# A two-layer graph network: where the destination one-hots are made, and when the rows of a step are opened

## The chip, the cores and the metric

The kernel runs on one core of one Trainium2 chip. The metric is device time in microseconds (us) of a whole execution: 2406.2 us in the median of three runs, 2404.22 to 2410.39. The execution that the profiler recorded took 2411.98 us, of which its span, from the first instruction to the last, is 2410.1 us. Engines are named PE (matrix engine, TensorE), DVE (VectorE), ACT (ScalarE), POOL (GpSimd) and SP (SyncE, which issues most DMAs).

## The reference

Two layers of message passing over one graph of 6250 nodes and 206250 edges (100000 random pairs in both directions and a loop for each node), 48 features per node. Layer 0 computes a message for each edge, from 40 edge attributes and from the features of its destination; layer 1 repeats five times a sum over neighbours.

```
h = relu(layernorm(x))
# layer 0, per edge (src, dst)
gate = silu(edge_attr @ W1.T + b1) @ W2.T + b2 + <emb[z[src]], emb[z[dst]] @ adaptW.T>
msg  = gate * h[dst] * cutoff(dist) * mult[dst]
agg  = segment_sum(msg, src) / segment_sum(mult[dst], src)
x = x + layernorm(h + agg) * gamma + beta
# layer 1
h = relu(layernorm(x));  w = dinv[row] * dinv[col]
for 5 steps:  u = 0.2 * segment_sum(w * u[row], col) + 0.8 * h
x = x + u
```

## The kernel before

Nodes stand in TILES = 49 tiles of 128, edges in chunks of 128, sorted by destination. Gathers and sums are matrix products with one-hot matrices that are made on the chip.

Layer 0 weaves two jobs into one stream, in the same order on every engine (`over_all`):

- A **turn** makes the edge-count matrix of 16 groups of edges. DVE compares (`hot_tile` L1101, `hot_low` L1103) and multiplies (`hot_mult` L1106); PE multiplies one half of the edges into `counts` (16 matmuls, L952), adds `ps_tot` (16, L958) and then does the other half (16, L952); ACT copies each half of `counts` to `full` (L888, two copies a half). PE's second half waits until ACT has emptied the first, and the next turn's first half until ACT has emptied the second.
- A **pair** i is 2048 edges of the message path, worked in four **points** k = 0 to 3, each of which serves several pairs at different stages. Point 0: DVE splits the raw attributes (L1116, L1120), PE moves kept edges together (`move`, L963 to L966), ACT copies `outrow` (L899). Point 1: DVE makes the one-hot `hot` (L1124); PE brings the facts of the edges into `bank_e` (L999), their destinations into `bank_c` (L1003), counts ranks (L976 to L981), reads features with `hot_dst` (L971) and makes the gate (L1016); ACT fills `parts` (L904 to L906). Point 2: PE's first edge product (L1024), ACT's `chosen` (L911). Point 3: DVE's chain L1134 to L1160 and then `hot_dst` (L1163), which compares the destination of each edge with the partition number; ACT's Silu `hid` (L916), `run16` (L919) and two copies to `early` (L923, L924).

A block is 8 turns and 5 pairs (20 points); after turn t come the points m with 8m // 20 == t. So after turn 0 stand points 0, 1, 2 of a pair; after turn 1: 3, 0; turn 2: 1, 2, 3; turn 3: 0, 1; turn 4: 2, 3, 0; turn 5: 1, 2; turn 6: 3, 0, 1; turn 7: 2, 3. There are 20 such blocks: the first and the last written out, the 18 between in a loop of two blocks per iteration, so that there are 8 jumps back, one at the end of every second block. Every engine works its own list strictly in this order. PE's point 1 waits for semaphore `f_run` (ACT has copied `run16` in the point 3 before), for `f_hott` (`hot_dst` is there), `f_ej` and `f_hid`. Attributes of a later pair are loaded by SP once ACT has filled `parts` (`f_fa`).

Layer 1 (`with_matrix`) multiplies by the counts matrix, which by then lies in DRAM: a row of 49 tiles (784 KB) at a time through a ring of 7 buffers. Each of 5 steps has 7 rounds of 7 rows; rows 0 to 3 of a round gather in PSUM bank `ps_u[0]`, rows 4 to 6 in `ps_u[1]`. After a bank's rows ACT copies its low part (`low_sum`, L1487) and DVE makes the next u from it (L1591 to L1601), in `u_hl`, of which there are two, for even and odd steps. Before a step PE waits for `d_u`, which DVE raises when the last round of the step before is worked.

Of the kernel before, what the change touches and what calls it, by code (L numbers as in the profile page):

```python
# [5 lines left out]
F32, I32, F16, BF = mybir.dt.float32, mybir.dt.int32, mybir.dt.float16, mybir.dt.bfloat16  # L6
ALU, ACT, AX = mybir.AluOpType, mybir.ActivationFunctionType, mybir.AxisListType

P = 128
# [46 lines left out]
RING = 7  # L56
# [7 lines left out]
def gnn_kernel(nc, x, src, dst, dist, attr_r, attr_t, mult_n, types, w1t, b1, w2e, emb, emb_t, adapt_t, gamma, beta,  # L64
               edge_pairs, dst_rows, dst_heads, dst_rounds, mult_rows, out):
    ctx = ExitStack()
    with ctx:
        stage = [ctx]

        def sb(name, shape, dt=F32):  # L70
            return stage[0].enter_context(nc.sbuf_tensor(name, shape, dt))
# [4 lines left out]
        def sem(name):  # L76
            return ctx.enter_context(nc.semaphore(name))

        def tiles(ap):
# [89 lines left out]
        d_lo, d_bank = ([sem(f"d_{n}{k}") for k in range(2)] for n in ("lo", "bank"))  # L169
        d_free, d_u, d_dve, d_sq, d_ac, d_chk, d_same, d_ok = (  # L170
            sem("d_" + n) for n in ("free", "u", "dve", "sq", "ac", "chk", "same", "ok"))
        s_fin = sem("s_fin")
# [5 lines left out]
            sem("f_" + n) for n in ("hot", "move", "m16", "ids", "acr", "hott", "feat", "rank", "run", "prod", "posf", "pos", "hmc", "ej"))  # L178
        f_rest, f_low, f_fa, f_ev, f_fact = (sem("f_" + n) for n in ("rest", "low", "fa", "ev", "fact"))
        f_h, f_hid, f_gate, f_m1, f_late, f_zero = (sem("f_" + n) for n in ("h", "hid", "gate", "m1", "late", "zero"))  # L180
# [339 lines left out]
        with ExitStack() as both:  # L520
# [181 lines left out]
            ok2 = sb("ok2", [P, 4])  # L702
            total = sb("total", [P, 1])
            w1s = sb("w1s", [3 * R, H])
            w1rest = sb("w1rest", [3 * R, H])
# [51 lines left out]
            def inside(i, d):  # L757

                return not isinstance(i, int) or 0 <= i + d < PAIRS
# [117 lines left out]
            def _(act):  # L877
# [15 lines left out]
                def point(i, b, k):  # L893
# [13 lines left out]
                    if k == 2 and inside(i, 3):  # L907
# [3 lines left out]
                        nc.scalar.activation(chosen[:, 1 - b, :], bank_a[0:WIDE, :], ACT.Copy).then_inc(f_ev, 1)  # L911
                    if k == 3 and inside(i, 2):
                        act.wait_ge(f_h, i + 3)
                        if not (isinstance(i, int) and i < -1):
                            act.wait_ge(f_gate, i + 2)
                        nc.scalar.activation(hid[0:H, :], ps_h[0:H, :], ACT.Silu, bias=b1s[:]).then_inc(f_hid, 1)  # L916
# [9 lines left out]
                def tile_point(i, k):  # L926
# [7 lines left out]
                    if k == 1:  # L934
                        if 1 <= i:
                            act.wait_ge(g_agg, i)
                            nc.scalar.activation(agg[:, i - 1, :], ps_agg, ACT.Copy).then_inc(g_out, 1)

                act.wait_ge(s_load, 16 * (len(loads) + 5))
                over_all(act, turn, point, tile_point)  # L940
# [133 lines left out]
            def _(dve):  # L1074
# [5 lines left out]
                dve.wait_ge(s_ones, 2)  # L1080
                dve.wait_ge(s_load, 16 * (len(loads) + 5))
                link(V.tensor_copy(w1x[:, 0, :], w1s[:]))
                link(V.tensor_tensor(w1rest[:], w1s[:], w1x[:, 0, :], ALU.subtract))
# [26 lines left out]
                def point(i, b, k):  # L1110
# [15 lines left out]
                    if k == 3:  # L1126
# [18 lines left out]
                        if inside(i, 1):  # L1145
# [14 lines left out]
                            V.tensor_tensor(outrow[:, 1 - b, :, 0:H], ps_gate, early[:, 1 - b, :, 0:H], ALU.mult).then_inc(f_m1, 1)  # L1160
                        if inside(i, 2):
                            dve.wait_ge(f_acr, i + 3)
                            V.tensor_scalar(hot_dst[:], bank_c[:].rearrange("p (c e) -> p c e", c=4), pidx_f[:], None, ALU.is_equal).then_inc(f_hott, 1)  # L1163

# [215 lines left out]
        with ExitStack() as st:  # L1380
# [123 lines left out]
            def _(pe):  # L1504
                def with_matrix():
                    for it in range(STEPS):
                        pe.wait_ge(d_u, it + 1)
                        with pe.Fori(0, ROUNDS) as r:
                            n = r + it * ROUNDS
                            for k, (j0, nj) in enumerate(PARTS):  # L1510
                                pe.wait_ge(d_bank[k], n + 1)
                                for j in range(j0, j0 + nj):
                                    wide = 2 * H + (1 if it == 0 else 0)
                                    pe.wait_ge(d_in[j], n * 16 + 16)
                                    pe.sem_inc(s_mark, 1)
                                    for t in range(TILES):
                                        last = nc.tensor.matmul(ps_u[k][:, j - j0, 0:wide], ring[:, j, t * P:(t + 1) * P],  # L1517
                                                                u_hl[:, it % 2, t, 0:wide], start=(t == 0), stop=(t == TILES - 1))
                                    last.then_inc(d_free, 1)

# [12 lines left out]
                pe.wait_ge(d_chk, 1)  # L1533
                nc.tensor.matmul(ps_same[:], ones1[:], same_d[:], start=True, stop=True).then_inc(d_same, 1)  # L1534
                pe.wait_ge(d_ok, 1)
# [3 lines left out]
            def _(dve):  # L1539
# [28 lines left out]
                def with_matrix():  # L1568
# [37 lines left out]
                    V.tensor_reduce(same_d[:], row[:, :, 0], AX.X, ALU.add).then_inc(d_chk, 1)  # L1606
                    dve.wait_ge(d_same, 1)
                    link(V.tensor_scalar(row2[:, 0, :], ps_same[:], float(NPAD), None, ALU.is_equal))
# [85 lines left out]
```

## Time and profile before

| engine | busy, us | share of the span | instructions |
|---|---|---|---|
| PE | 1749.5 | 73% | 30045 |
| DVE | 1568.3 | 65% | 3183 |
| ACT | 833.0 | 35% | 1964 |
| POOL | 577.6 | 24% | 519 |

Profiled execution 2411.98 us, span 2410.1 us. The woven stage of layer 0 with pairs runs from about 320 to 1440 us, the rest of the counts matrix and the sums per tile to about 1800, layer 1 from 1835.8 (first matmul of L1517) to the end. A busy share is a mean over these stages: what a change is worth in one of them is read from who waits there for whom. In the timelines each line is a run of equal instructions; the number in brackets is the engine's idle time before it and the instruction that ended that wait.

### The profile page before, as it was taken

What the parts mean: (1) busy time and instruction counts of PE and PEld (TensorE: products, weight loads), DVE (VectorE), ACT (ScalarE), POOL (GpSimd) and SP (SyncE); (2) the same over time, 40 slices, a digit from 0 to 9 for tenths busy, and PEclk for the clock granted to TensorE, in tenths of its full rate; (3) what the DMA queues carried; (4) which work ended last, traced back from release to release, by engine and by line L of the source; (5) the groups of instructions that cost most, each with busy time, mean ns of one, the idle gap of its engine ahead of it and who ended that gap; (6) DMA issues with size and microseconds to landing.
All of it is one profiled execution on the core that took longest, in us unless ns stands there. A gap on an engine that the chain in (4) does not pass through costs nothing. (4 is left out here: it accounts for less than half of the span.)

```text
span 2410.1 us, 75586 instructions
## 1 busy us (share of the span) xinstructions
PE 1749.5 (73%) x30045; PEld 1529.7 (63%) x30045; DVE 1568.3 (65%) x3183; ACT 833.0 (35%) x1964; POOL 577.6 (24%) x519
## 2 busy tenths in 40 slices
PE   1302288787877878787878876767535999999996
PEld 1300166666666666666666665666535999999996
DVE  4634988787888878788878967878785222222223
ACT  0113165555555555555555643333321000000000
POOL 2872024343434333343334440000000000000000
PEclk9999988888888788788788965565657999999998
DMA  7991022222223222222223213332316999899996
GB/s 217 389 209 44 19 79 93 85 86 91 84 86 113 85 91 92 85 93 85 83 85 93 94 71 114 110 101 91 109 46 246 364 339 375 335 376 342 346 361 206
DMA packets 150818, 386.49 MB, mean 160 GB/s; under 512 B 63773, under 2 KB 65341, under 8 KB 150317
## 3 DMA queue, kind: packets, MB, share of 16 engines
q1 hardware_dynamic: 133716, 345.96, 41.8%
q0 software_dynamic: 16848, 36.97, 4.6%
q8 instruction: 181, 2.97, 0.5%
q14 instruction: 73, 0.60, 0.1%
HBM read 280.67 MB, written 102.19 MB: 159 GB/s over the span
## 5 line engine op out<-in xcount | busy, mean ns | idle before, releaser
L852 POOL DMA_INDIRECT by_tile<-outrow,sidx x404 | 446.7, 1106 | 786.7 <-ACT outrow L899 501.8
L1517 PE MATMUL ps_u<-u_hl,ring 128*128 128x96 f16 (+1 forms) x12005 | 540.3, 208 | 71.2 <-DVEq L1578 57.1
L1517 PEld LDWEIGHTS ps_u<-u_hl,ring 128*128 128x128 fp8e4 x12005 | 538.9, 98 | 72.6 <-issue 72.6
L888 ACT ACTIVATE full<-counts 128x392 fp8e4<-128x392 f32 x800 | 354.3, 495 | 649.1 <-PE counts L952 634.0
L952 PE MATMUL counts<-hot_tile,hot_low 64*128 64x49 f16 x6400 | 276.2, 195 | 270.9 <-DVE hot_mult L1106 229.0
L952 PEld LDWEIGHTS counts<-hot_tile,hot_low 64*128 64x128 f16 x6400 | 231.9, 102 | 363.1 <-issue 208.5
L1103 DVE TENSOR_TENSOR hot_low<-cols,e_low 128x2048 f16<-128x2048 f16 x200 | 243.8, 1219 | 0.0
L958 PE MATMUL ps_tot<-hot_mult,hot_low 128*128 128x98 f16 x3200 | 224.8, 234 | 0.0
L1591 DVE TENSOR_TENSOR t_sb<-ps_u,low_sum 128x192 f32<-128x192 f32 x70 | 23.2, 331 | 294.7 <-ACT low_sum L1487 294.7
L1106 DVE TENSOR_TENSOR hot_mult<-hot_tile,e_mult 128x784 f16<-128x784 f16 x400 | 207.4, 560 | 0.0
L1487 ACT ACTIVATE low_sum<-ps_u 128x192 f32<-128x192 f32 x70 | 21.8, 312 | 533.2 <-PE ps_u L1517 533.2
L958 PEld LDWEIGHTS ps_tot<-hot_mult,hot_low 128*128 128x128 f16 x3200 | 189.6, 112 | 10.1
L965 PEld LDWEIGHTS bank_a<-win 128*126 128x126 bf16 x1616 | 140.1, 166 | 12.1 <-issue 6.7
L965 PE MATMUL bank_a<-win 128*126 128x128 bf16 x1616 | 139.3, 251 | 0.0
L1016 PE MATMUL bank_b<-w2s,hid 49*128 49x48 f32 x808 | 126.5, 303 | 0.0
L1101 DVE TENSOR_TENSOR hot_tile<-cols,e_tile 128x784 f16<-128x784 f16 x200 | 111.9, 559 | 20.0 <-issue 19.4
L1124 DVE TENSOR_TENSOR win<-cols_b,place 128x2048 bf16<-128x2048 bf16 x101 | 123.1, 1219 | 0.0
L1016 PEld LDWEIGHTS bank_b<-w2s,hid 49*128 49x128 f32 x808 | 113.2, 214 | 7.5
L607 PE MATMUL rank<-keep,below 128*128 128x202 f16 x8 | 4.3, 535 | 128.2 <-DVE keep L649 128.2
L1024 PE MATMUL bank_d<-chosen,w1x 120*48 120x512 bf16 x303 | 95.2, 428 | 0.0
L1134 DVE CAST moved<-bank_e 128x12 f16<-128x12 f32 x101 | 16.9, 168 | 116.1 <-PE bank_e L981 116.1
L1116 DVE TENSOR_TENSOR win<-win 128x640 f32<-128x640 f32 x101 | 82.6, 818 | 9.1 <-DMA win<-in_attr_r 7.0
(287 smaller groups left out, 2541.2 us busy)
## 6 DMA issues: line engine op xcount, KB each, us to landing
ring<-counts_d SPq DMA_DIRECT2D x245, 784.0 KB, 5.9
counts_d<-full SPq DMA_DIRECT2D x50, 784.0 KB, 4.8
win<-in_attr_r SPq DMA_DIRECT2D x101, 320.0 KB, 3.1
by_tile<-zrows SPq DMA_DIRECT2D x14, 1848.0 KB, 19.4
win<-by_tile SPq DMA_DIRECT2D x98, 264.0 KB, 2.9
by_tile<-outrow,sidx POOLq DMA_INDIRECT x404
dwin<-by_dst SPq DMA_DIRECT2D x101, 60.0 KB
by_dst<-drow SPq DMA_DIRECT2D x1, 2940.0 KB, 21.0
```

Source lines behind the costliest of these rows:

```text
L852: pool.indirect_dma_start(by_tile[c // 2][:, :], bass.IndirectOffsetOnAxis(ap=sidx[:, b, c:c + 1], axis=0), outrow[:, b, c, :], None).then ...
L888: last = nc.scalar.activation(full[:, slot, h, :, w0:w0 + 8], counts[:, i, 0:8 * TILES].rearrange("p (w t) -> p t w", w=8), ACT.Copy, scal ...
L952: last = nc.tensor.matmul(counts[:, w // 8, (w % 8) * TILES:(w % 8 + 1) * TILES], hot_low[edges, t % 2, w // 2, :, w % 2], hot_tile[edges, ...
L958: nc.tensor.matmul(ps_tot, hot_low[:, t % 2, w // 2, :, w % 2], hot_mult[:, t % 2, w // 2, :, :, w % 2], start=False, stop=False)
L965: nc.tensor.matmul(bank_a[0:WIDE, BANDS[k]:BANDS[k] + ROOM], parts[:, b, k, :], here[:, k // 2, :, k % 2], start=False, stop=False)
L1016: last = nc.tensor.matmul(ps_gate[:, c, :], hid[:, c * P:(c + 1) * P], w2s[:], start=True, stop=True)
L1024: last = nc.tensor.matmul(ps_h[0:H, :], w1x[:, h, :], chosen[0:3 * R, b, :], start=(h == 0), stop=(h == 2))
L1101: V.tensor_tensor(hot_tile[:, t % 2], columns(half, TILES), pairs(e_tile[:, bass.ds(col, WPT)], half, TILES), ALU.is_equal).then_inc(c_key, 1)
L1103: V.tensor_tensor(hot_low[:, t % 2], columns(half, P), pairs(e_low[:, bass.ds(col, WPT)], half, P), ALU.is_equal)
L1106: last = V.tensor_tensor(hot_mult[:, t % 2, :, k], hot_tile[:, t % 2], pairs(e_mult[k][:, bass.ds(col, WPT)], half, TILES), ALU.mult)
L1124: V.tensor_tensor(hot[:, b], cols_b[:].unsqueeze(1).to_broadcast([P, BATCH, ROOM, 2]), pairs(flat[:, bass.ds((i + 4) * (2 * BATCH), 2 * BA ...
L1517: last = nc.tensor.matmul(ps_u[k][:, j - j0, 0:wide], ring[:, j, t * P:(t + 1) * P], u_hl[:, it % 2, t, 0:wide], start=(t == 0), stop=(t = ...
```

## The change

Two parts, and a reused semaphore. In layer 0 `hot_dst` is no longer made by DVE in one compare at the end of point 3, but by ACT in two activations at the head of its point 3: Square of (destination - partition number) into a new tile `apart`, and Relu of (1 - `apart`), which is 1 where they are equal and 0 elsewhere, since both are whole numbers. Between the two ACT waits for its own semaphore `f_apart`. In layer 1, before steps 1 to 4, PE opens row 0 and row 4 of the step's first round: 42 of the 49 products of each, those that use tiles of u which the last round of the step before does not write. Only then it waits for `d_u` and does the remaining 7 of each in their turn. The first round of these steps is therefore written out ahead of the loop.

```diff
@@ scalar, point 3
                     if k == 3 and inside(i, 2):
+                        act.wait_ge(f_acr, i + 3)
+                        if not (isinstance(i, int) and i < -1):
+                            act.wait_ge(f_feat, i + 2)
+                        nc.scalar.activation(apart[:], bank_c[:], ACT.Square, bias=neg_p[:]).then_inc(f_apart, 1)
+                        act.wait_ge(f_apart, i + 3)
+                        nc.scalar.activation(hot_dst[:].rearrange("p c e -> p (c e)"), apart[:], ACT.Relu, bias=onesf[:, 0:1], scale=-1.0).then_inc(f_hott, 1)
                         act.wait_ge(f_h, i + 3)
@@ vector, set-up
+                link(V.tensor_scalar(neg_p[:], pidx_f[:], -1.0, None, ALU.mult))
@@ vector, point 3, after outrow
-                        if inside(i, 2):
-                            dve.wait_ge(f_acr, i + 3)
-                            V.tensor_scalar(hot_dst[:], bank_c[:].rearrange("p (c e) -> p c e", c=4), pidx_f[:], None, ALU.is_equal).then_inc(f_hott, 1)
@@ tensor, layer 1
+                    def begin(it, n, k, j0):
+                        pe.wait_ge(d_bank[k], n + 1)
+                        pe.wait_ge(d_in[j0], n * 16 + 16)
+                        products(it, n, j0, j0, k, 0, TILES - RING)
...
                     for it in range(STEPS):
-                        pe.wait_ge(d_u, it + 1)
-                        with pe.Fori(0, ROUNDS) as r:
...
+                        if it == 0:
+                            pe.wait_ge(d_u, 1)
+                        else:
+                            pe.wait_ge(d_dve, (it * ROUNDS - 1) * 10)
+                            for k, (j0, nj) in enumerate(PARTS):
+                                begin(it, it * ROUNDS, k, j0)
+                            pe.wait_ge(d_u, it + 1)
+                            for k, (j0, nj) in enumerate(PARTS):
+                                row_group(it, it * ROUNDS, k, j0, nj, True)
+                        with pe.Fori(1 if it else 0, ROUNDS) as r:
+                            for k, (j0, nj) in enumerate(PARTS):
+                                row_group(it, r + it * ROUNDS, k, j0, nj, False)
```

The order on the engines, at the places that matter. First ACT, in the loop of layer 0, after turn 6 (the two copies `full` of that turn's second half come just ahead). Before:

```order
L916 ACTIVATE hid<-bank_d,b1s 48x512 [waits f_gate,f_h]
L919 ACTIVATE run<-bank_e 128x100 [waits f_prod]
L923 ACTIVATE early<-bank_b 128x4x32 [waits f_late,f_m1]
L924 ACTIVATE early<-moved 128x4
L898 ISA [waits f_ej]
L899 ACTIVATE outrow<-early 128x4x81 [waits f_put1,f_put0]
```

The same place after the change (lines are numbered by the changed kernel):

```order
L918 ACTIVATE apart<-bank_c,neg_p 128x512 [waits f_feat,f_acr]
L920 ACTIVATE hot_dst<-apart,onesf 128x512 [waits f_apart]
L924 ACTIVATE hid<-bank_d,b1s 48x512 [waits f_gate,f_h]
L927 ACTIVATE run<-bank_e 128x100 [waits f_prod]
L931 ACTIVATE early<-bank_b 128x4x32 [waits f_late,f_m1]
L932 ACTIVATE early<-moved 128x4
```

Two activations stand ahead of `hid` and `run16`; everything behind them is as it was. The same holds for each of the five points 3 of a block. No table load of ACT is added in the loop.

PE at the border of two steps in layer 1, before (the rows of the border between steps 0 and 1, and the first row that follows):

```order
L1508 COMPARE_AND_BRANCH
L1508 UNCONDITIONAL_BRANCH [waits d_u]
L1508 ISA
L1514 ISA [waits d_bank0]
L1517 MATMUL ps_u<-u_hl,ring 128x96 [waits d_in0]
L1517 MATMUL ps_u<-u_hl,ring 128x96 x48
```

The same border after the change:

```order
L1545 COMPARE_AND_BRANCH
L1516 MATMUL ps_u<-u_hl,ring 128x96 [waits d_in0,d_bank0,d_dve]
L1516 MATMUL ps_u<-u_hl,ring 128x96 x41
L1516 MATMUL ps_u<-u_hl,ring 128x96 [waits d_in4,d_bank1]
L1516 MATMUL ps_u<-u_hl,ring 128x96 x41
L1516 MATMUL ps_u<-u_hl,ring 128x96 [waits d_u]
L1516 MATMUL ps_u<-u_hl,ring 128x96 x6
```

The wait for `d_u` has moved behind 84 matmuls.

## Rows read from the trace of the kernel before

**Rows 1.** Waits from 380 to 1440 us: in total, times, longest

```profile
DVE moved L1134 <- PE bank_e L981: 111.3, 52, 3.6
...
PE bank_e L999 <- issue: 5.7, 19, 0.3
```

**Rows 2.** Groups by line and form, 380 to 1500 us: busy, mean ns

```profile
L1163 DVE TENSOR_SCALAR hot_dst<-bank_c,pidx_f 128x512 bf16<-128x512 f32 x94 | 69.7, 742 | 0.0
...
L916 ACT ACTIVATE hid<-bank_d,b1s 48x512 f32<-48x512 f32 x94 | 63.7, 677 | 42.2 <-PE bank_d L1024 42.2
...
L911 ACT ACTIVATE chosen<-bank_a 126x512 bf16<-126x512 f32 x93 | 55.7, 599 | 0.7
```

**Rows 3.** Timeline of ACT after turn 6 of a block: start, length, what

```profile
828.96 0.67 ACT L916 ACTIVATE hid<-bank_d,b1s 48x512 f32<-48x512 f32 x1
829.53 0.24 ACT L919 ACTIVATE run<-bank_e 128x100 f16<-128x100 f32 x1
...
830.21 0.48 ACT L899 ACTIVATE outrow<-early 128x324 f32<-128x324 f32 x1 [0.17 <-ACT early L924]
```

**Rows 4.** Timeline of PE in the same place: point 1, then turn 7

```profile
829.87 0.24 PE L999 MATMUL bank_e<-ident_b,chosen 126*128 126x6 bf16 x4 [0.30 <-issue]
...
832.07 0.59 PE L952 MATMUL counts<-hot_tile,hot_low 64*128 64x49 f16 x16
```

**Rows 5.** Timeline at a jump back: DVE's first of turn 0, then PE's

```profile
890.95 0.57 DVE L1101 TENSOR_TENSOR hot_tile<-cols,e_tile 128x784 f16<-128x784 f16 x1 [2.40 <-issue]
...
893.74 0.84 PE L952 MATMUL counts<-hot_tile,hot_low 64*128 64x49 f16 x16 [4.26 <-DVE hot_mult L1106]
```

**Rows 6.** ACT's wait before `full` of turns 0, 5 and 2

```profile
725.06 0.89 ACT L888 ACTIVATE full<-counts 128x392 fp8e4<-128x392 f32 x2 [0.79 <-PE counts L952]
...
821.28 0.89 ACT L888 ACTIVATE full<-counts 128x392 fp8e4<-128x392 f32 x2 [1.27 <-PE counts L952]
...
851.54 0.89 ACT L888 ACTIVATE full<-counts 128x392 fp8e4<-128x392 f32 x2 [0.87 <-PE counts L952]
```

**Rows 7.** PE's first `counts` of turn 0 in two blocks without a jump

```profile
724.35 0.59 PE L952 MATMUL counts<-hot_tile,hot_low 64*128 64x49 f16 x16 [1.76 <-DVE hot_mult L1106]
...
836.85 0.84 PE L952 MATMUL counts<-hot_tile,hot_low 64*128 64x49 f16 x16 [1.77 <-DVE hot_mult L1106]
```

**Rows 8.** PE, point 1 after turn 2: its first and the next point's first

```profile
853.02 0.26 PE L999 MATMUL bank_e<-ident_b,chosen 126*128 126x6 bf16 x4
...
856.99 1.47 PE L1024 MATMUL bank_d<-chosen,w1x 120*48 120x512 bf16 x3
```

**Rows 9.** DVE in point 3 after turn 2, PE's first of turn 3

```profile
745.47 0.74 DVE L1163 TENSOR_SCALAR hot_dst<-bank_c,pidx_f 128x512 bf16<-128x512 f32 x1
746.12 0.56 DVE L1101 TENSOR_TENSOR hot_tile<-cols,e_tile 128x784 f16<-128x784 f16 x1
...
748.90 0.84 PE L952 MATMUL counts<-hot_tile,hot_low 64*128 64x49 f16 x16 [2.74 <-DVE hot_mult L1106]
```

**Rows 10.** DVE, point 0 after turn 1 in a block without a jump

```profile
733.18 0.83 DVE L1116 TENSOR_TENSOR win<-win 128x640 f32<-128x640 f32 x1 [1.25 <-DMA win<-in_attr_r]
```

**Rows 11.** Layer 1, PE's first run of matmuls in step 1

```profile
1949.44 15.74 PE L1517 MATMUL ps_u<-u_hl,ring 128*128 128x96 f16 x325 [3.60 <-DVEq L1603]
```

**Rows 12.** A stretch: PE, PEld, DVE, ACT, POOL busy, granted clock, DMA share, GB/s

```profile
1949.40:1952.80 3.40, 3.36 (x47) 3.39 (x48) 0.00 (x0) 0.00 (x0) 0.00 (x0) 0.56 0.34 138
```

**Rows 13.** ACT's copy after a round's last row, steps 0, 1, 1, 4, 4

```profile
1945.88 0.29 ACT L1487 ACTIVATE low_sum<-ps_u 128x144 f32<-128x144 f32 x1 [6.29 <-PE ps_u L1517]
...
2041.06 0.29 ACT L1487 ACTIVATE low_sum<-ps_u 128x144 f32<-128x144 f32 x1 [6.10 <-PE ps_u L1517]
...
2056.08 0.29 ACT L1487 ACTIVATE low_sum<-ps_u 128x144 f32<-128x144 f32 x1 [6.10 <-PE ps_u L1517]
...
2374.99 0.29 ACT L1487 ACTIVATE low_sum<-ps_u 128x144 f32<-128x144 f32 x1 [6.10 <-PE ps_u L1517]
...
2390.21 0.29 ACT L1487 ACTIVATE low_sum<-ps_u 128x144 f32<-128x144 f32 x1 [6.10 <-PE ps_u L1517]
```

More of the change, by code:

```diff
@@ L169, in gnn_kernel @@
         d_lo, d_bank = ([sem(f"d_{n}{k}") for k in range(2)] for n in ("lo", "bank"))
-        d_free, d_u, d_dve, d_sq, d_ac, d_chk, d_same, d_ok = (
-            sem("d_" + n) for n in ("free", "u", "dve", "sq", "ac", "chk", "same", "ok"))
+        d_free, d_u, d_dve, d_sq, d_ac, d_chk, d_ok = (
+            sem("d_" + n) for n in ("free", "u", "dve", "sq", "ac", "chk", "ok"))
         s_fin = sem("s_fin")
@@ L178, in gnn_kernel @@
             sem("f_" + n) for n in ("hot", "move", "m16", "ids", "acr", "hott", "feat", "rank", "run", "prod", "posf", "pos", "hmc", "ej"))
-        f_rest, f_low, f_fa, f_ev, f_fact = (sem("f_" + n) for n in ("rest", "low", "fa", "ev", "fact"))
+        f_rest, f_low, f_fa, f_ev, f_fact, f_apart = (sem("f_" + n) for n in ("rest", "low", "fa", "ev", "fact", "apart"))
         f_h, f_hid, f_gate, f_m1, f_late, f_zero = (sem("f_" + n) for n in ("h", "hid", "gate", "m1", "late", "zero"))
@@ L703, in gnn_kernel @@
             total = sb("total", [P, 1])
+            neg_p = sb("neg_p", [P, 1])
+            apart = sb("apart", [P, 4 * P], BF)
             w1s = sb("w1s", [3 * R, H])
@@ L937, in tile_point @@
                             nc.scalar.activation(agg[:, i - 1, :], ps_agg, ACT.Copy).then_inc(g_out, 1)
+                act.wait_ge(c_dve, 1)
                 act.wait_ge(s_load, 16 * (len(loads) + 5))
@@ L1505, in with_matrix, with products @@
                 def with_matrix():
+                    def products(it, n, j, j0, k, t0, t1):
+                        wide = 2 * H + (1 if it == 0 else 0)
+                        for t in range(t0, t1):
+                            last = nc.tensor.matmul(ps_u[k][:, j - j0, 0:wide], ring[:, j, t * P:(t + 1) * P],
+                                                    u_hl[:, it % 2, t, 0:wide], start=(t == 0), stop=(t == TILES - 1))
+                        return last
+                    def begin(it, n, k, j0):
+                        pe.wait_ge(d_bank[k], n + 1)
+                        pe.wait_ge(d_in[j0], n * 16 + 16)
+                        products(it, n, j0, j0, k, 0, TILES - RING)
@@ new lines, in row_group @@
+                    def row_group(it, n, k, j0, nj, begun):
+                        if not begun:
+                            pe.wait_ge(d_bank[k], n + 1)
+                        for j in range(j0, j0 + nj):
+                            first = TILES - RING if begun and j == j0 else 0
+                            if not first:
+                                pe.wait_ge(d_in[j], n * 16 + 16)
+                                pe.sem_inc(s_mark, 1)
+                            products(it, n, j, j0, k, first, TILES).then_inc(d_free, 1)
@@ L1506, in with_matrix @@
                     for it in range(STEPS):
-                        pe.wait_ge(d_u, it + 1)
-                        with pe.Fori(0, ROUNDS) as r:
-                            n = r + it * ROUNDS
+                        if it == 0:
+                            pe.wait_ge(d_u, 1)
+                        else:
+                            pe.wait_ge(d_dve, (it * ROUNDS - 1) * 10)
                             for k, (j0, nj) in enumerate(PARTS):
[L1511 to L1519, printed above, removed]
+                                begin(it, it * ROUNDS, k, j0)
+                            pe.wait_ge(d_u, it + 1)
+                            for k, (j0, nj) in enumerate(PARTS):
+                                row_group(it, it * ROUNDS, k, j0, nj, True)
@@ L1533, in _ @@
                 pe.wait_ge(d_chk, 1)
-                nc.tensor.matmul(ps_same[:], ones1[:], same_d[:], start=True, stop=True).then_inc(d_same, 1)
+                nc.tensor.matmul(ps_same[:], ones1[:], same_d[:], start=True, stop=True).then_inc(c_sum, 1)
                 pe.wait_ge(d_ok, 1)
@@ L1606, in with_matrix @@
                     V.tensor_reduce(same_d[:], row[:, :, 0], AX.X, ALU.add).then_inc(d_chk, 1)
-                    dve.wait_ge(d_same, 1)
+                    dve.wait_ge(c_sum, 3)
                     link(V.tensor_scalar(row2[:, 0, :], ps_same[:], float(NPAD), None, ALU.is_equal))
```

## The prediction, made before the changed kernel was run

> **What bounds the kernel now.** I read the engine table first, then the waits by stage, then the timelines of a few blocks. The table says that nothing is saturated over the whole, so only chains can be worth something. In the stage with the pairs two lists lean on each other: DVE waits 111 us for PE's ranks (`moved` behind `bank_e`) [rows 1], PE waits for DVE's `hot_mult` before most turns [rows 5, 7, 9]. Followed backwards from such a wait, the chain runs over long unbroken stretches of DVE, and all five `hot_dst` of a block lie in them. That is the case for the change. The case against it is in ACT's list, which is 35% busy but stands in series with PE twice in every turn. In layer 1 the whole chain is PE, with a hole before each of steps 1 to 4 [rows 11].
>
> **What the two activations cost on ACT.** No row shows Square or Relu over 512 columns here. `hid` is the nearest: 512 columns, one activation with a bias read per partition, 0.677 us, and the next activation starts 0.57 us after it (829.53 - 828.96) [rows 2, 3]. `chosen` has 512 columns without such a bias and takes 0.599 us, its successor starting 0.48 later; that is the lower end [rows 2]. Both new ones have the bias, so I take the value of `hid`. Between them ACT waits for its own result, which costs 0.17 us where it does so now (`outrow` behind `early`) [rows 3]. So: 0.68 + 0.17 + 0.57 = 1.42 us a point, at least 0.60 + 0.17 + 0.48 = 1.25. An upper end is the longer pair of 0.74 and 0.17 and 0.74, 1.65, if nothing overlaps behind them (0.742 is the DVE compare over the same 512 columns) [rows 2].
>
> The bias is what the row of `hid` adds to that of `chosen`: 78 ns. The Trainium skill, "ScalarE: Activation LUTs", section "What ACT_TABLE_LOAD costs", states about 280 ns plus 0.833 ns an element for an activation with a per-partition bias and about 93 ns for the bias itself; this trace has 677 where it gives 706. By the page a pair would be an estimated 1.49 us and the sum for layer 0 one to two us more; the trace's value is used.
>
> **Where they lie on the path: layer 0, 20 blocks.** A block's five points 3 follow turns 1, 2, 4, 6 and 7. They differ.
>
> - After turn 6 point 1 of the next pair follows at once. PE's point 1 needs `run16`, which ACT copies behind `hid`. PE already waits there, 0.30 us, in all 19 blocks of the window [rows 1, 4]: `run16` ends at 829.77, PE goes on at 829.87. Square and Relu stand ahead of `hid`, so PE's point 1, turn 7 behind it and DVE's next point 3 all move by the full pair: +1.42 us. This is a new stall, and DVE's saving can't help it, since DVE is not what is late.
> - After turn 7, no jump: ACT now waits 0.79 us before turn 0's `full` [rows 6], PE 1.76 for DVE [rows 7]. ACT becomes the late one by 1.42 - 0.79 = +0.63.
> - After turn 4: ACT has 1.27 us of wait [rows 6]: +0.15, the DVE saving lying under it.
> - After turn 1: ACT has 0.87 us [rows 6], so +0.55 where DVE has just been prompt. In the blocks without a jump DVE's next work waits for the attributes' DMA anyway (1.25 us) [rows 10] and ACT has more room there: 0.
> - After turn 2: ACT waits for PE's first edge product before `hid`, and the pair fits in that wait. Here DVE does decide: PE waits 2.74 us for its `hot_mult` [rows 9], and without `hot_dst` (0.65 us from its start to that of its successor, 746.12 - 745.47) [rows 9] it comes earlier: -0.65.
>
> DVE's other four savings, up to 4 x 0.65 = 2.6 us a block, go into waits for ACT, PE or the DMA. At a jump DVE needs 2.40 us to come back and PE waits 4.26 [rows 5]; the +1.42 of turn 6 is absorbed there. ACT's own jump isn't seen (its wait hides it), so a jump block costs between 0 and +1; I take 0.
>
> Sum without the clock: 12 blocks without a jump at 1.42 + 0.63 - 0.65 = 1.40 make +16.8; 8 with one at 0.55 - 0.65 = -0.1 make -0.8; turn 4, 20 x 0.15 = +3. Together +19.
>
> **The clock.** PE's new wait in point 1 after turn 6 is 0.30 + 1.42 = 1.72 us, as long as the waits before turn 0: after 1.77 us (836.85) the 16 matmuls took 0.84 us, after 1.76 us (724.35) 0.59, that is 1.2 and 2.4 GHz [rows 7]. It fell in three of the eight such blocks between jumps that I read this way. A point 1 at 1.2 GHz lasts 856.99 - 853.02 = 3.97 us [rows 8] against 832.07 - 829.87 = 2.20 at 2.4 [rows 4]: +1.77. 20 x 3/8 x 1.77 = 13, of which jumps swallow a third: +9. Layer 0 is then **+28 us**. The setup's extra instruction (`neg_p`) is a fraction of a us.
>
> The Trainium skill, "TensorE: Matmul & The Clock Gate", section "A second HAM failure mode: psum-queue depth-cycling", says that short idle moments of PE between groups of matmuls make its clock swing between the two levels. It speaks against this change; the rows here show both outcomes after equal waits. If it held at each new wait, the slow rival below would be the forecast.
>
> **Layer 1.** The fourth border ends with the last round of step 4: from the last row of step 0 to that of step 4 it is 2390.21 - 1945.88 = 444.33 us [rows 13]. A round takes 2056.08 - 2041.06 = 15.02 in steps 1 to 3 and 2390.21 - 2374.99 = 15.22 in step 4 [rows 13]. 21 x 15.02 + 7 x 15.22 = 421.96, so the four borders cost 22.4 us: the hole of 3.6 us [rows 11] and a lower clock behind it (0.56 of full speed on average in the 3.4 us that follow) [rows 12]. The 84 opened matmuls take 84 x 15.02 / 343 = 3.68 us, as long as the hole, so PE finds `d_u` raised when it needs it. They are no extra work. What is late next: row 0 is freed 3.68 + 7 products after the border, so SP's next load starts later than at full pace, but not later than now, where PE stands still as long. I leave 0.5 us a border for waits: **-20.4 us**. Lower bound of the gain: the hole closes by half because the code behind the loop is read late (DVE's jump of 2.40 us is the nearest row [rows 5]) and the clock dips, 22.4 - 4 x (2.4 + 1.2) = 8; upper bound 22.4.
>
> **Sum.** 28 - 20.4 = +7.6 on the profiled 2411.98, 2419.6. That execution lies 5.8 over the median of the runs; on the median it is 2413.8, and I say **2413 us**.
>
> **Rivals.**
> - *Slow clock everywhere* (slower). One mechanism: PE's 1.72 us of idleness in point 1 after turn 6 drops the clock in every block. It decides from the point where such a wait is followed by 0.84 us for 16 `counts` matmuls in over two thirds of the blocks. 20 x 1.77 = 35 instead of 9: 2439 us. For it: the block at 836.85; against it: the one at 724.35 [rows 7].
> - *Cheap pair, steady clock* (faster). 1.25 us a pair and no new dips: blocks without a jump 1.25 + 0.46 - 0.65 = 1.06, 12.7; with one 0.38 - 0.65, -2.2; turn 4: 0. Layer 0 +10.5, in all -10: 2396 us. For it: `chosen` at 0.599; waits of 1.76 without a dip.
> - *DVE is the path* (faster). All of 5 x 0.65 x 20 = 65 us comes back: 2406 - 65 - 20 = 2321. For it: five `hot_dst` in the chain. Against: PE's 0.30 us for `run16` and ACT's waits of 0.79 to 1.27, all shorter than the pair.
> - *The opening stalls* (slower). Only 8 us of layer 1 come back: 2426.
>
> **How the numbers follow.** Forecast 0.36 (its own range 2402 to 2426), slow clock 0.17, cheap pair 0.25, DVE the path 0.05, stalled opening 0.17. A measurement of this kernel tells 0.3%, 7 us, from no change: faster below 2399, slower above 2413.5. Faster: 0.05, 0.2 of the cheap pair and 0.04 of the forecast, 0.29. Same: 0.05 of the cheap pair, 0.16 of the forecast, 0.05 of the others, 0.26. Slower: 0.45. For eight in ten I take 2388 to 2438: it leaves out DVE as the path and half of the slow clock.
>
> **What the changed profile would show.** Right: Square and Relu near 0.68 us each with 0.17 between; PE waiting about 1.7 us ahead of L999's successor in point 1 after turn 6, in every block; turn 2 to turn 3 shorter by 0.65; before turn 0 and turn 2 PE's second half of `counts` waiting for ACT; PE's wait for `d_u` gone and the clock full over the borders of layer 1, 105 to 107 us from border to border. Wrong: if PE's wait in point 1 stays at 0.3, ACT's pair is hidden and the DVE saving counts; if the matmuls of layer 1 still show holes or a round above 15.3 us, the opening or the row loads are the error; if `hot_mult` is still what PE waits for before turns 0 and 5, ACT was not late.

## The result and the profile after

The changed kernel takes 2439.5 us (median of 4 runs, 2435.31 to 2444.43), the one before 2406.5: ratio 1.0133, 95% interval 1.0111 to 1.0155. It is slower, by 33 us where 7 were forecast, and 1.5 us outside the range. The profiled execution took 2435.31 us (span 2433.6).

The engine line of the page, busy us, share of the span and instructions:

```profile
PE 1775.5 (73%) x30045; PEld 1546.9 (64%) x30045; DVE 1508.4 (62%) x3083; ACT 959.1 (39%) x2166; POOL 585.6 (24%) x519
```

The waits from 380 to 1440 us (total, times, longest) that answer to [rows 1]; first two lines of the kernel before that [rows 1] leave out, then the changed kernel:

```profile
PE counts L952 <- DVE hot_mult L1106: 147.7, 74, 5.1
...
PE counts L952 <- ACT full L888: 25.8, 116, 1.2
```

```profile
DVE moved L1144 <- PE bank_e L990: 170.5, 90, 5.1
PE counts L961 <- DVE hot_mult L1116: 90.2, 44, 6.0
PE counts L961 <- ACT full L890: 68.7, 114, 3.6
PE bank_e L1008 <- issue: 31.3, 19, 1.7
```

DVE lost 60 us of work (1568.3 before) and waits 59 us longer for PE's ranks (111.3 before). PE waits 57 us less for DVE, but 43 us more for ACT's `full`. ACT gained 126 us of work. PE's wait at the head of point 1 grew from 5.7 to 31.3 us over the same 19 blocks.

The pair in the groups from 380 to 1500 us (busy us, mean ns, idle before), against [rows 2]:

```profile
L920 ACT ACTIVATE hot_dst<-apart,onesf 128x512 bf16<-128x512 bf16 x95 | 68.6, 722 | 3.1
...
L918 ACT ACTIVATE apart<-bank_c,neg_p 128x512 bf16<-128x512 f32 x94 | 65.5, 697 | 0.0
```

And in ACT's timeline after turn 6 (start, length, what), against [rows 3]:

```profile
905.43 0.69 ACT L918 ACTIVATE apart<-bank_c,neg_p 128x512 bf16<-128x512 f32 x1
906.15 0.72 ACT L920 ACTIVATE hot_dst<-apart,onesf 128x512 bf16<-128x512 bf16 x1
906.78 0.67 ACT L924 ACTIVATE hid<-bank_d,b1s 48x512 f32<-48x512 f32 x1
907.35 0.23 ACT L927 ACTIVATE run<-bank_e 128x100 f16<-128x100 f32 x1
```

`hid` starts 906.78 - 905.43 = 1.35 us after the Square. PE in the same place (against [rows 4]):

```profile
905.65 0.38 PE L975 MATMUL bank_a<-zero_b 128*126 128x512 bf16 x1
907.68 0.24 PE L1008 MATMUL bank_e<-ident_b,chosen 126*128 126x6 bf16 x4 [1.65 <-issue]
...
908.95 1.59 PE L1025 MATMUL bank_b<-w2s,hid 49*128 49x48 f32 x8
910.34 0.86 PE L961 MATMUL counts<-hot_tile,hot_low 64*128 64x49 f16 x16
```

The wait is 1.65 us, 0.30 + 1.35, and ends where `run16` ends (907.35 + 0.23). Later in the same point the clock is at 1.2 GHz: the eight gate matmuls take 1.59 us (1.09 at 2.4 GHz) and 16 of `counts` 0.86 (0.59).

To see the sum I took from PE's timeline, block by block, the start of the second half of `counts` of every turn. Blocks are numbered from 0. Means over blocks 2 to 19, the last column over 2 to 18, in us (a jump back lies at the end of eight of them; 7>0 is the way over a block's end):

| | 7>0, no jump | 7>0, jump | 1>2 after a jump | 2>3 after a jump / else | 4>5 | 6>7 | block |
|---|---|---|---|---|---|---|---|
| before | 4.99 | 7.78 | 5.04 | 10.82 / 10.88 | 5.91 | 6.25 | 56.21 |
| after | 5.46 | 9.01 | 5.39 | 9.62 / 9.02 | 5.88 | 8.5 | 58.08 |

The 1.23 us that the border with a jump gained are in part given back: 0>1 behind a jump went from 9.90 to 9.06. In part this is a stop of PE two matmuls into that turn's second half, 0.9 to 1.7 us in all eight jump blocks before (shown under "The clock" below). In six of the eight it is gone after the change, where PE stands still two matmuls earlier, waiting for ACT.

At the jump a second engine has become late. ACT's timeline of after:

```profile
917.00 0.20 ACT L932 ACTIVATE early<-moved 128x4 f32<-128x4 f16 x1
920.09 0.89 ACT L890 ACTIVATE full<-counts 128x392 fp8e4<-128x392 f32 x2 [2.89 <-issue]
```

And PE's (against [rows 5]):

```profile
916.88 0.84 PE L961 MATMUL counts<-hot_tile,hot_low 64*128 64x49 f16 x16 [2.07 <-DVE hot_mult L1116]
917.66 1.49 PE L967 MATMUL ps_tot<-hot_mult,hot_low 128*128 128x98 f16 x16
921.03 1.03 PE L961 MATMUL counts<-hot_tile,hot_low 64*128 64x49 f16 x16 [1.88 <-ACT full L890]
```

`counts` lay ready for ACT from 917.7 on, but ACT starts at 920.09, after 2.89 us that end with its own issue: its way over the jump, hidden before under its wait for PE. It comes to the jump later by the pair, and PE stands 1.88 us for it.

Layer 1, ACT's timeline: the last `low_sum` of step 0 and of step 4 (against [rows 13]):

```profile
1987.68 0.29 ACT L1494 ACTIVATE low_sum<-ps_u 128x144 f32<-128x144 f32 x1 [6.29 <-PE ps_u L1516]
...
2413.73 0.29 ACT L1494 ACTIVATE low_sum<-ps_u 128x144 f32<-128x144 f32 x1 [6.10 <-PE ps_u L1516]
```

And what is left of the hole in PE's timeline of step 1 (against [rows 11]):

```profile
1990.38 0.82 PE L1516 MATMUL ps_u<-u_hl,ring 128*128 128x96 f16 x15 [0.91 <-DMA ring<-counts_d]
```

2413.73 - 1987.68 = 426.05 us, 18.3 less than before. (Layer 1 begins 41.3 us later than before in these two traces. The 20 blocks last 42.4 us longer, but began 4.6 us earlier, and what lies between them and layer 1 adds the remaining 3.5. The profiled execution of before lay 6 us above its median and this one 4 below, so medians tell of 10 us more.)

### The profile page after: what moved, and what is told of

Same layout as the page of the kernel before. It is cut to its first block and busy times, and to the rows that moved or that the text cites. A ratio compares the mean times of both kernels' runs of the same rounds, so it can differ in the third digit from the quotient of the medians.

```text
span 2433.6 us, 75773 instructions
## 1 busy us (share of the span) xinstructions
PE 1775.5 (73%) x30045; PEld 1546.9 (64%) x30045; DVE 1508.4 (62%) x3083; ACT 959.1 (39%) x2166; POOL 585.6 (24%) x519
## 5 line engine op out<-in xcount | busy, mean ns | idle before, releaser
L854 POOL DMA_INDIRECT by_tile<-outrow,sidx x404 | 455.6, 1128 | 823.9 <-ACT outrow L901 592.6
L1516 PE MATMUL ps_u<-u_hl,ring 128*128 128x96 f16 (+1 forms) x12005 | 532.5, 207 | 60.8 <-DVEq L1606 56.7
L1516 PEld LDWEIGHTS ps_u<-u_hl,ring 128*128 128x128 fp8e4 x12005 | 531.3, 98 | 62.0 <-issue 61.7
L961 PE MATMUL counts<-hot_tile,hot_low 64*128 64x49 f16 x6400 | 287.2, 199 | 254.5 <-DVE hot_mult L1116 172.7
L961 PEld LDWEIGHTS counts<-hot_tile,hot_low 64*128 64x128 f16 x6400 | 244.8, 105 | 350.1 <-issue 142.8
L967 PE MATMUL ps_tot<-hot_mult,hot_low 128*128 128x98 f16 x3200 | 236.5, 241 | 0.0
L967 PEld LDWEIGHTS ps_tot<-hot_mult,hot_low 128*128 128x128 f16 x3200 | 200.2, 117 | 10.5
L1033 PE MATMUL bank_d<-chosen,w1x 120*48 120x512 bf16 x303 | 103.6, 460 | 0.0
```

The lines of the kernel that those rows point to most:

```text
L854: pool.indirect_dma_start(by_tile[c // 2][:, :], bass.IndirectOffsetOnAxis(ap=sidx[:, b, c:c + 1], axis=0), outrow[:, b, c, :], None).then ...
L961: last = nc.tensor.matmul(counts[:, w // 8, (w % 8) * TILES:(w % 8 + 1) * TILES], hot_low[edges, t % 2, w // 2, :, w % 2], hot_tile[edges, ...
L967: nc.tensor.matmul(ps_tot, hot_low[:, t % 2, w // 2, :, w % 2], hot_mult[:, t % 2, w // 2, :, :, w % 2], start=False, stop=False)
L1033: last = nc.tensor.matmul(ps_h[0:H, :], w1x[:, h, :], chosen[0:3 * R, b, :], start=(h == 0), stop=(h == 2))
```

## The experiments

Each is timed against the kernel before on its own chip (medians 2406.0, 2409.0, 2407.7 and 2408.8 us in the four groups). "Changed" is the changed kernel. A ratio is to the group's own kernel before. Differences in us are between medians, of different groups too; since these groups' own medians differ by 3 us, and by the ratios e7 is 24 us below e1 (18 by medians) and e11 22 below e7 (27 by medians), such a difference can be some 5 us off.

**The two halves.** One kernel has only the early rows of layer 1, the other only the pair on ScalarE.

```diff
  e1: at point 3, ACT: - Square, - Relu;  DVE: + tensor_scalar(hot_dst, bank_c, pidx_f, is_equal)
  e2: with_matrix() as before the change
```

> Only the second half of the change: rows 0 and 4 opened early at the borders of layer 1; hot_dst stays on VectorE. Theory (the halves add up, layer 1 gave 18.3 us by ScalarE's copies after a round's last row, 444.3 against 426.1 us over four steps): 2388 us, layer 0 as before. Rival (the opening only works because layer 0 left the engines in another state, or costs something at the entry): 2395 us or more.

Measured: 2391.7 us, ratio 0.9938 (0.9912 to 0.9963).

> Only the first half of the change: hot_dst by Square and Relu on ScalarE; layer 1 as before. Theory (the halves add up): 2458 us, 52 us over the kernel before or less by the scatter of a run, at least 2448; a block of eight turns near 57.9 us instead of 55.9. Rival (layer 0's loss depends on the other half): under 2440 us.

Measured: 2451.9 us, 1.0197 (1.0161 to 1.0233). -14.3 and +45.9 us add up to +32, the change's +33: the halves don't touch each other beyond the noise. e1 fell between its two expectations. Layer 1 gave 14.3 us (9 to 21 by the interval) of the 20.4 forecast, and all of the loss, and most of the error (46 us for 28), is in layer 0.

**The place of the pair.** The pair at point 2, one turn earlier on ACT wherever points 2 and 3 lie in different turns.

```diff
-                    if k == 3 and inside(i, 2):
+                    if k == 2 and inside(i, 2):     # behind chosen; hid stays at point 3
                         act.wait_ge(f_acr, i + 3)
```

> Both halves, but ScalarE makes hot_dst at the end of its point 2, behind chosen, instead of at the head of point 3. The points 2 follow turns 0, 2, 4, 5 and 7, so nothing new stands ahead of run16 after turn 6. Theory (the wait of PE for run16 after turn 6 and the clock that falls behind it are the loss): from turn 6 to turn 7 again 6.25 us, with a small cost after turn 5 (0.80 us of ScalarE's wait against 1.35 us: +0.55) and after turn 7; layer 0 within 10 us of before, 2385 to 2400 us in all. Rival (ScalarE's 1.35 us a point cost the same wherever they stand, because ScalarE is in series with PE in each turn): 2430 us or more.

Measured: 2394.4 us, 0.996 (0.994 to 0.9979). PE's wait after turn 6 is back at what it was:

```profile
884.44 0.24 PE L1009 MATMUL bank_e<-ident_b,chosen 126*128 126x6 bf16 x4 [0.29 <-issue]
```

6>7 is 6.25 us again at 2.4 GHz, and 5>6, where the pair stands now, grew only from 5.26 to 5.67. The same work in another place costs 45 us less. What cost was the place.

**What lies behind the stall.** `run16` ahead of the Square (e9), then also the two copies into `early` (e12); in both PE's write of `bank_c` waits for the Square, not for the Relu, so they change that wait as well as the order.

```diff
  e9  at point 3: + run16, Square, Relu, Silu, - run16, early, early
  e12 at point 3: + run16, + early, + early, Square, Relu, Silu
-                                pe.wait_ge(f_hott, i + 2)
+                                pe.wait_ge(f_apart, i + 2)
```

> The changed kernel with one step moved: at point 3 ScalarE writes run16 first, then Square, Relu, Silu; and PE's broadcast into bank_c waits for the Square (its last reader) and no longer for the Relu. Theory (behind turn 6 PE waits for run16 alone, 1.65 us, since it stands behind the pair): PE's first wait there disappears; the features and the gate, 0.7 and 1.3 us later, then wait 0.2 to 0.5 us each for the Relu and the Silu, so turn 6 takes 6.5 to 7.0 us and not 8.6, the clock stays at 2.4 GHz there, and 20 x 1.8 = 36 us go: 2403 (2395 to 2412). Rival (PE would wait for hot_dst or hid as long, or what is saved behind turn 6 is lost in turns 0 to 2 as in e8): 2425 to 2440.

Measured: 2416.8 us, 1.0048 (1.0025 to 1.0071): 22 us less than changed, not 36. PE's timeline of e9 after turn 6:

```profile
891.92 0.39 PE L1013 MATMUL bank_c<-chosen,ident_b 126*128 126x512 bf16 x1 [0.20 <-ACT apart L921]
...
893.59 0.59 PE L981 MATMUL bank_b<-dwin,hot_dst 128*128 128x80 bf16 x12 [0.85 <-ACT early L933]
```

And ACT's:

```profile
891.90 0.72 ACT L923 ACTIVATE hot_dst<-apart,onesf 128x512 bf16<-128x512 bf16 x1
...
893.25 0.20 ACT L933 ACTIVATE early<-moved 128x4 f32<-128x4 f16 x1
```

The first wait is gone. The features then wait 0.85 us, and not for the Relu, which ended at 892.6: they overwrite the bank that `early` is copied from, and start 0.14 us behind that copy. A second waiter stood behind the first.

> As e9_run16_first, and the two copies into early stand ahead of the Square too (order at point 3: run16, early, early, Square, Relu, Silu). e9 showed PE's features starting at 893.59 us, 0.14 us behind the end of the second copy (893.25 + 0.20), not behind the Relu (891.90 + 0.72). Theory (behind turn 6 PE waits in turn for run16 and for early, and both stood behind the pair): the features come 0.5 us sooner than in e9, turn 6 takes 6.5 to 6.8 us (7.16 at full clock in e9, 8.6 in the changed kernel) and no longer ends at 1.2 GHz; 20 x 0.6 to 1.0 us less than e9's 2416.8: 2397 to 2405. Rival (the Silu for the gate takes over the wait in full, or the copies, which wait for VectorE's outrow, hold the Square up behind turn 2): turn 6 at 7.1 us, 2412 to 2420.

Measured: 2396.2 us, 0.9951 (0.9934 to 0.9968), 0.8 us below the range. 6>7 takes 6.7 to 6.8 us. What is left of the waits, in PE's timeline of e12:

```profile
883.09 0.39 PE L1012 MATMUL bank_c<-chosen,ident_b 126*128 126x512 bf16 x1 [0.47 <-ACT apart L926]
...
884.03 0.59 PE L980 MATMUL bank_b<-dwin,hot_dst 128*128 128x80 bf16 x12
```

So the stall was three waits of one engine on ACT's list at point 3, and the pair stood ahead of them all. Reordering that list, with PE's wait moved to the Square, takes 43 us off the changed kernel. The share of the moved wait was not measured by itself.

**What DVE's relief is worth.** No one-hots at all (e5), and DVE's compare kept beside a Square and a Relu on spare tiles (e6).

```diff
  e5: - Square, - Relu, - every wait for f_hott;  + V.memset(hot_dst[:], 0.0) at the start
  e6: DVE: + tensor_scalar(hot_dst, ...);  ACT: - wait f_feat, Square apart <- hot_idle, Relu hot_idle <- apart
```

> The destination one-hots are not made at all, neither on VectorE nor on ScalarE: hot_dst is set once to zero, and nothing waits for it (the features and so the output are not the reference's). The early rows of layer 1 stay. Against e1_rows_only (2391.7 us, where VectorE compares at every point) this shows what VectorE gains by losing 0.65 us at each of 95 points when nobody pays for it. Theory (VectorE's relief counts only where VectorE sets the next half's start, after turn 2 and at the jump; elsewhere PE has its own work in front): 1.0 to 2.0 us a block, so 2352 to 2372 us. Rival 1 (relief is worth nothing anywhere): 2388 to 2392. Rival 2 (VectorE is the path at all points): 95 x 0.65 = 62 us less, 2330. The wait of PE after turn 6 is 0.3 us and the clock stays at 2.4 GHz there by the theory, since no pair stands ahead of run16.

Measured: 2366.0 us, 25.7 below e1. Within the range of the first theory; 7>0 without a jump falls to 3.9 us, 1>2 behind a jump to 4.40, 4>5 to 5.38. But in the nine blocks 2 to 18 with no jump ahead of them 1>2 rises to 10.4 us on average (6.3 before). DVE waits there for the attributes of a later pair and PE for DVE; the lines are DVE's, PE's and DVE's sum from 380 to 1440 us (7.0 us before):

```profile
720.64 0.89 DVE L1117 TENSOR_TENSOR win<-win 128x640 f32<-128x640 f32 x1 [3.98 <-DMA win<-in_attr_r]
```

```profile
725.09 0.84 PE L955 MATMUL counts<-hot_tile,hot_low 64*128 64x49 f16 x16 [5.62 <-DVE hot_mult L1107]
```

```profile
DVE win L1117 <- DMA win<-in_attr_r: 40.9, 10, 4.7
```

So part of what the relief could bring is held back by this load.

> The changed kernel, where VectorE keeps its compare (and makes hot_dst), and ScalarE still runs a Square and a Relu of the same size at the head of point 3, behind the same wait, on spare tiles: the price of the pair without VectorE's relief. Theory (the pair ahead of run16 costs what it costs on ScalarE, and VectorE's relief gave 1 to 2 us a block back): 20 to 40 us above the changed kernel, 2458 to 2478 us, with PE's wait ahead of point 1 after turn 6 at 1.6 us as in the changed kernel and the clock at 1.2 GHz behind it in nearly every block. Rival (the relief was worth nothing in the changed kernel): 2436 to 2443, as changed.

Measured: 2456.5 us, 1.0205 (1.0182 to 1.0227), 17 above changed and 1.5 below the range. PE's wait at point 1, 380 to 1440 us:

```profile
PE bank_e L1007 <- issue: 30.2, 18, 1.7
```

The expectation on the clock did not come. Behind waits as long as in changed it fell in 9 of blocks 1 to 19 and held in 10, where 6>7 is 7.62 us. PE in e6, a block where it held and the next one, where it fell:

```profile
1030.28 0.24 PE L1007 MATMUL bank_e<-ident_b,chosen 126*128 126x6 bf16 x4 [1.67 <-issue]
...
1032.48 0.59 PE L960 MATMUL counts<-hot_tile,hot_low 64*128 64x49 f16 x16
...
1091.04 0.24 PE L1007 MATMUL bank_e<-ident_b,chosen 126*128 126x6 bf16 x4 [1.68 <-issue]
...
1093.53 0.86 PE L960 MATMUL counts<-hot_tile,hot_low 64*128 64x49 f16 x16
```

The mean granted clock says the same of every execution: 0.837 to 0.845 of full speed in e6's five, 0.827 to 0.829 in changed's four. Why it held more often is open.

DVE's 62 us (95 x 0.65) are worth 17 us with the pair in place and 26 when nobody pays; the pair costs 65 us (e6 - e1). It trades 65 for 17. Both are net of a clock that fell less often in e6: had it fallen after turn 6 in every block, an estimated 10 x 0.9 = 9 us more (0.9 as found with e4 below) would be on either side.

**The pair where DVE is late.** ACT makes the one-hots only at the point 3 after turn 2, DVE at the other four.

```diff
+ place_of[:] = [b, j]                       # ahead of every point
+ ACT: if place_of[1] == 1: Square, Relu
+ DVE: if inside(i, 2) and place_of[1] != 1: tensor_scalar(hot_dst, ...)
```

> The pair runs on ScalarE only at the points (1,3), which stand behind turn 2, one in five; at the other four VectorE compares as before. The early rows of layer 1 stay. Theory (the pair hurts behind turns 6 and 7 and in front of 2, where PE waits for what ScalarE makes; behind turn 2 VectorE is late and PE idles for it anyway): 0.65 to 1.3 us less a block than e1_rows_only (2391.7), so 2366 to 2379 us, below both kernels. Rival (the pair costs wherever it stands, or VectorE's relief there is swallowed by the jump and the clock): 2390 to 2400.

Measured: 2373.4 us, 0.984 (0.9816 to 0.9864), 18.3 us below e1 and faster than both kernels. ACT's timeline of e7 at that point:

```profile
1066.28 0.69 ACT L923 ACTIVATE apart<-bank_c,neg_p 128x512 bf16<-128x512 f32 x1
...
1068.49 0.20 ACT L937 ACTIVATE early<-moved 128x4 f32<-128x4 f16 x1
1069.99 0.89 ACT L894 ACTIVATE full<-counts 128x392 fp8e4<-128x392 f32 x2 [1.30 <-PE counts L966]
```

And PE's:

```profile
1069.27 0.60 PE L966 MATMUL counts<-hot_tile,hot_low 64*128 64x49 f16 x16 [2.73 <-DVE hot_mult L1121]
```

ACT still has 1.30 us to spare behind its list, and PE waits for DVE: here the trade is sound.

> e7_pair_after_turn2 with run16 ahead of the Square or the Silu at every point 3. Theory (the 0.30 us that PE waits behind turn 6 in the kernel before is already for run16, behind the Silu): turn 6 takes 5.95 instead of 6.25 us, 20 x 0.3 = 6 us less than e7's 2373.4: 2367 (2361 to 2371). Rival (the 0.30 us is PE's own issue, no wait): 6.25 us stays, 2371 to 2376.

Measured: 2370.4 us, 0.9852 (0.982 to 0.9883), the same as e7 within the intervals, which can't tell the two expectations apart. Neither theory's number for 6>7 came: 6.19 us. The 0.3 us before point 1 did go, but turn 7 then waits 0.22 us for DVE.

**The clock.** While PE waits for `run16` it multiplies zeros: 24 matmuls of 98 columns (e4), or 6 of 512 into `bank_c` (e8).

```diff
+ PE, behind move() after turn 6:  for _ in range(24): matmul(ps_tot, zero16, ones16[:, 0:98])      # e4
+                                  wait f_apart; for _ in range(6): matmul(bank_c, zero_b, 512 columns)   # e8
```

> The changed kernel with 24 matmuls more on PE in each block, between point 0 and point 1 after turn 6, where PE otherwise idles 1.65 us. Their weights are zeros and they add nothing to ps_tot. They last about 1.4 us. Theory (a good part of the loss is the clock, which falls behind this idle time in every block): the clock stays at 2.4 GHz after turn 6, from turn 6 to turn 7 falls from 8.6 to about 7.7 us, and 20 to 30 us come back: 2410 to 2420 us. Rival (the fall of the clock is incidental, the wait itself is the cost): 2435 to 2445 us.

Measured: 2432.0 us, 1.0119 (1.0083 to 1.0156). PE in e4 after turn 6, then in turn 0 behind the jump:

```profile
897.01 1.20 PE L1080 MATMUL ps_tot<-ones,zero 128*128 128x98 f16 x24
898.83 0.24 PE L1010 MATMUL bank_e<-ident_b,chosen 126*128 126x6 bf16 x4 [0.61 <-issue]
...
907.70 0.59 PE L963 MATMUL counts<-hot_tile,hot_low 64*128 64x49 f16 x10 [3.65 <-DVE hot_mult L1122]
912.30 0.41 PE L963 MATMUL counts<-hot_tile,hot_low 64*128 64x49 f16 x6 [4.01 <-issue]
```

Point 1 starts at the same moment as in changed, but the clock stays up: 6>7 is 7.60 us, 6.25 + 1.35, in all blocks, against 8.5. So the lower clock costs 0.9 us there, and 5.46 - 5.21 = 0.25 in the border behind it. But the sum falls by 7.5 us only, where 20 to 30 were expected: in all eight jump blocks PE stops 4.0 to 4.3 us in the middle of 16 matmuls whose operands are there, and the border takes 11.5 us.

> The changed kernel; while PE waits for run16 behind turn 6 it runs 6 matmuls of zeros, 128x512, into bank_c once the Square has read it, where e4 had 24 of 98 columns: the same time in a quarter of the instructions. Theory (e4 kept the clock at 2.4 GHz and saved 0.9 us behind turn 6 in every block, but its 24 more matmuls a turn lengthened the way over the loop's jump from some 8.6 to 11.5 us, by code that comes late): with few instructions the jump stays near 8.6 us, and e4's 2432.0 falls by 8 x 3 us to 2405 to 2418. Rival 1 (the jump's price in e4 came from something other than the number of instructions): 2428 to 2435. Rival 2 (the clock's fall was not what cost in the changed kernel): no fall of the clock, and 2436 to 2442.

Measured: 2448.1 us, 1.0165 (1.0145 to 1.0185): above every expectation and above changed. The clock held after turn 6 (6>7 7.59 us), but the border with a jump takes 10.3 us. Here the stop comes in PE's timeline after 12 of the 16 of `ps_tot`:

```profile
918.46 1.16 PE L969 MATMUL ps_tot<-hot_mult,hot_low 128*128 128x98 f16 x12
922.87 0.49 PE L969 MATMUL ps_tot<-hot_mult,hot_low 128*128 128x98 f16 x4 [3.26 <-issue]
```

In the kernel before the same kind of stop, 1.7 us here, comes two matmuls into the second half of `counts`:

```profile
895.94 0.26 PE L952 MATMUL counts<-hot_tile,hot_low 64*128 64x49 f16 x2
897.88 0.77 PE L952 MATMUL counts<-hot_tile,hot_low 64*128 64x49 f16 x14 [1.68 <-issue]
```

Counted from the first `counts` matmul behind the jump: after 34 matmuls before, 28 in e8 (6 added), 10 in e4 (24 added), at every jump where the stop shows. The matmuls added in block 0, 6 or 24, stand ahead of the loop, those added in a pass lie behind the stop. So the stop moves, matmul for matmul, with the length of the program ahead of the loop, which points to program code that comes late. The Trainium skill, "Runtime: NRT & Kernel Launch", section "Instruction fetch mechanics", says that an engine's instruction memory is refilled in blocks of 256 instructions, one while the last runs; stops at 34, 28 and 10 matmuls, at one place of the whole program, agree with that. In e8 the clock also fell more often in turn 2 (2>3 10.0 us behind a jump and 10.2 elsewhere, against 9.6 and 9.0). Why a kernel that stays at 2.4 GHz in turn 6 loses it in turn 2 is open.

**Fewer jumps.** e7 with six blocks in a pass of the loop.

```diff
-                with engine.Fori(0, FIRST_BLOCKS // 2 - 1) as k:
+                with engine.Fori(0, (FIRST_BLOCKS - 2) // 6) as k:
```

> e7_pair_after_turn2 with six blocks in a pass of the loop instead of two, so two jumps instead of eight among the same 20 blocks. Theory (at each jump every engine reads code anew: DVE starts 3 us late and PE stops once more in turn 0; the border with a jump takes 7.8 us and the one without 5.3): 6 x 2.5 = 15 us less than e7's 2373.4: 2358 (2352 to 2366). Rival (a longer straight program is itself read late, or the time goes back to the clock in turns 0 to 2, as happened in e8): 2370 to 2385.

Measured: 2346.3 us, 0.9747 (0.9716 to 0.9777), the fastest, 27 us below e7 (15 expected, and 6 us below the range) and 93 below changed. Six borders went from 8.0 to 5.3 us (16 us); and turn 0>1 behind a jump takes 10.0 us, elsewhere 8.4, another 6 x 1.6 = 10, which the expectation left out.

## Why the prediction was wrong, step by step

The layer-0 terms of the sum over 20 blocks, in us, with what the block table gives:

| step | forecast | measured |
|---|---|---|
| stall after turn 6, without the clock | 12 x 1.42 = 17 (jump blocks: absorbed) | 20 x 1.35 = 27 |
| the clock | 9 | 20 x 0.9 + 12 x 0.25 = 21 |
| after turn 7, no jump | 12 x 0.63 = 8 | 12 x (0.47 - 0.25) = 3 |
| the jump border itself | 0 | 8 x 1.23 = 10 |
| turn 0 (0>1) | 0 | 12 x 0.63 - 8 x 0.84 = 1 |
| after turn 1 | 8 x 0.55 = 4 | 20 x 0.35 = 7 |
| after turn 2 | -13 | -30 |
| after turn 3 | 0 | 3 |
| after turn 4 | 3 | 1 (block 0 alone 1.7) |
| sum | 28 | 43 (42.4 in the traces) |

- **Two steps failed.** *The clock*: after waits of 1.76 and 1.77 us it had fallen once and held once [rows 7], and I took 3 of 8 blocks. It fell after all the 1.65 us waits of blocks 1 to 19, so in this kernel the rival *slow clock everywhere* had the mechanism right. A fall was put at 1.77 us and cost 0.9, or 1.15 with the border behind it. A clock that falls is no rule for every such wait: in e6 it held after 10 of 19. The rival's 2439 us is met by luck, not by its own sum: it had 35 us for the clock, which cost 21, and nothing for the jumps. *The jump*: I let it absorb the 1.42 us of turn 6 and took 0 from a range of 0 to 1. The wait of PE there looked like slack, but ACT has a jump of its own under it, which the trace of before couldn't show; the table has 8 x (1.35 + 1.23) = 21 us for what was put at nothing, of which turn 0 behind the jump gives 8 x 0.84 = 7 back. So the pair of turn 6 is not absorbed, while the border and turn 0 together cost 0.39 us, inside the range of 0 to 1.
- **Right:** the pair (1.35 for 1.42; between them ACT lost 0.03 us and not 0.17), the place of the new stall and its length (1.65 for 1.72), and that DVE's saving does not help there: with the same work on ACT, e3 and e12 remove the loss of layer 0 but for some 3 to 5 us, and e9 about half of it.
- **After turn 2** the mechanism was right and the size wrong. Where the clock is up in both kernels 2>3 went from 8.71 (block 19 alone) to 8.04, and where it is down in both from 11.34 to 10.68, the forecast 0.65; the rest is that PE ran there at 1.2 GHz in fewer blocks. That gave back 17 us which I had not foreseen, by luck, as why the clock was up there more often is open; only this kept the two failed steps from costing more.
- **After turns 1 and 4** the sizes are small: 7 and 1 for 4 and 3. Turn 0 and turn 3 were not in the sum and cost 1 and 3.
- **Layer 1** gave 18.3 us in the trace for 20.4, and 14.3 in e1 by medians, whose own trace has 429.46 us for the 426.05 of changed, 14.9 less than before. Holes of 0.3 to 1.3 us are left (0.91 at the first border), and one of a step's first two rounds still takes up to 1.5 us more than 15.0. The 0.5 us a border was 1.0 by the forecast's own sum. It is 1.4 by the rounds of changed, (426.05 - 28 x 15.02) / 4, as step 4 ran at 15.02 a round and not 15.22.
- *DVE is the path* is refuted by e5 (26 us for 62, though the attributes' load holds part of it back), *cheap pair* by the clock and by a pair of 1.35 us, *the opening stalls* by e1: 14.3 us, of which the interval begins at 9, for 8.

## What to carry to other kernels

Moving work from a busier to an idler engine is priced where it is put in the idler engine's order: read what stands behind it in that list and who waits for each piece. Here the same two instructions cost 65 us and brought 17 at the head of the list, came out nearly even in a better order (2394 and 2396 us for e1's 2392), and gained 18 at the one point in five where the other engine was late. A wait at a loop's jump isn't slack until it is known which other engines have their own way over the jump beneath it.

## What the runs showed of the hardware

- At a jump back an engine is silent for 2.1 to 4.6 us (DVE 2.1 to 3.3 in the kernel before, 2.40 in [rows 5]; ACT 2.4 to 4.6 after the change, 2.89 in the row above), and PE stops again 10 to 34 matmuls later for 0.9 to 4.3 us; the place moves with the number of matmuls ahead of the loop. Two jumps instead of eight gave 27 us (22 by the ratios).
- TensorE fell to 1.2 GHz after the idle 1.65 us of turn 6 in blocks 1 to 19 of the changed kernel, in 9 of these 19 after 1.67 to 1.68 us in e6, and stayed at 2.4 GHz when 1.2 us of zeros filled that hole (0.61 us left idle, e4). The saving was not kept: e8 was up in turn 6 and slower in all.
- A Relu that waits for the Square right ahead of it starts 0.03 us after that one's end in the rows, with a bias on each: 0.697 and 0.722 us for 512 columns.
